# RWKV-7 time mixing with a gated expert layer: values, keys and gate as full-array products, laid out by quarter with DMAs on chip

**Profiler page.** One profiled execution on the slowest core, in us unless ns is written; L12 is line 12 of the kernel. 1 busy time (PEld: TensorE's weight loads), 2 busy tenths in 40 slices (PEclk: granted clock), 3 DMA queues, 4 the chain that ended last, 5 costly groups with the idle time before them and its releaser, 6 DMA issues.

```text
span 474.2 us, 24967 instructions; the slowest of 8 cores (462.0 to 474.2 us)
## 1 busy us (share of the span) xinstructions
PE 383.4 (81%) x11532; PEld 283.1 (60%) x11532; DVE 246.6 (52%) x599; ACT 150.7 (32%) x402; POOL 149.0 (31%) x184
## 2 busy tenths in 40 slices
PE   4576798779879887978899879966987978888994
PEld 3444576656655665756666656654655756666663
DVE  1353866876635556434363567556463544243455
ACT  1205516434430344123412541522224222023322
POOL 1020523443152306330633162514333133141121
PEclk9577859979985999697969998998899697899996
DMA  6950000000000000000000000000000000000001
GB/s 139 289 163 23 3 1 26 5 3 3 6 3 3 3 4 5 3 3 4 5 1 4 4 3 3 6 4 4 5 3 4 4 5 4 4 4 4 3 14 35
DMA packets 6296, 9.64 MB, mean 20 GB/s; under 512 B 1904, under 2 KB 4272, under 8 KB 5936
## 3 DMA queue, kind: packets, MB, share of 16 engines
q1 hardware_dynamic: 6192, 8.05, 5.9%
HBM read 7.52 MB, written 0.52 MB: 17 GB/s over the span
## 4 chain that ended last, share of the span: by engine, by line
PE 74%; issue 13%; DVE 6%; ACT 4%; SPq 2%; DMA 1%; DVEq 0%; ACTq 0%
PE ps L536 6%; PE ps L640 5%; PE ps L353 5%; PE ps L360 5%; PE ps L413 4%; PE ps L379 4%; PE ps L436 4%; PE ps L469 4%; PE ps L572 4%; PE ps L580 3%; PE ps L592 3%; PE ps L559 3%; PE ps L550 3%; PE ps L452 2%; PE ps L605 2%
## 5 line engine op out<-in xcount | busy, mean ns | idle before, releaser
L1490 POOL TENSOR_TENSOR bk<-bk,tot 128x512 f32<-128x512 f32 x40 | 54.5, 1363 | 90.0 <-PE ps L536 90.0
L1497 POOL TENSOR_TENSOR dec<-state,tot_chunk 128x128 f32<-128x128 f32 x63 | 31.0, 493 | 134.3 <-DVE state L1870 134.0
L536 PE MATMUL ps<-bk,ar 64*32 64x32 f32 x3200 | 40.5, 201 | 18.7 <-issue 13.9
L1870 DVE TENSOR_TENSOR state<-dec,ps 128x128 f32<-128x128 f32 x63 | 17.8, 282 | 62.1 <-PE ps L640 61.7
L536 PEld LDWEIGHTS ps<-bk,ar 64*32 64x32 f32 x3200 | 35.7, 112 | 23.7 <-issue 23.1
L1083 ACT ACTIVATE pp<-ps 128x64 f32<-128x64 f32 x64 | 14.2, 222 | 110.8 <-PE ps L580 110.4
L1693 DVE SCALAR_TENSOR_TENSOR mtmp<-ps,prm,dx 128x256 f32<-128x256 f32 x72 | 30.9, 475 | 17.0 <-PE ps L413 17.0
L1082 ACT ACT_TABLE_LOAD x21 | 26.9, 1283 | 32.5 <-PE ps L390 15.0
L1827 DVE TENSOR_TENSOR ar<-ar,tot 128x256 f32<-128x256 f32 (+1 forms) x40 | 24.9, 621 | 22.8 <-PE ps L536 22.7
L1815 DVE COPY_PREDICATED gq<-c_mask_g,ps 128x256 f32<-128x256 int32 (+1 forms) x40 | 26.1, 652 | 19.5 <-PE ps L536 17.6
L1083 ACT ACTIVATE zs<-ps 128x64 f32<-128x64 f32 x64 | 14.3, 223 | 67.7 <-PE ps L605 67.6
(11 more groups left out here) (172 smaller groups left out, 828.2 us busy)
## 6 DMA issues: line engine op xcount, KB each, us to landing
x_in<-x SPq DMA_DIRECT2D x6, 256.0 KB, 4.6
w_wi<-w_wi_dram SPq DMA_DIRECT2D x1, 1024.0 KB, 8.9
w_wo<-w_wo_dram SPq DMA_DIRECT2D x1, 1024.0 KB, 11.6
x_own<-x SPq DMA_DIRECT2D x2, 256.0 KB, 6.3
w_lora_B<-w_lora_B_dram SPq DMA_DIRECT2D x1, 512.0 KB, 10.7
out<-xmt SPq DMA_DIRECT2D x4, 128.0 KB, 1.7
w_kW<-w_kW_dram SPq DMA_DIRECT2D x1, 256.0 KB, 3.7
w_vW<-w_vW_dram SPq DMA_DIRECT2D x1, 256.0 KB, 5.4
```

The source lines that it names most:

```text
L536: last = mm(packed(dst, m), a[half(h), q, g, h // 2, t], left(bk[half(h), :, g, h // 2, t], m), start=True, stop=True)
L1490: tt(v, v, d, ALU.mult).then_inc(S("bk_scaled"), 1)
L1497: tt(dec[:, :, :], state[:, :, :], tot_chunk[steps["chain"] % 2][:, g, :, j].unsqueeze(2).to_broadcast([128, 2, N]), ALU.mult).then_inc(S( ...
```

**Old kernel.**

- median of 3 runs: 472.47 us (470.98 to 478.43)
- profiled execution: 476.13 us
- its span, slowest core (core 2): 474.2 us (the cores: 462.0 to 474.2)
- granted clock of core 2, mean: 0.861 of full speed
- PE busy (matmul): 383.4 us, 81%, 11532 records
- PEld busy (weight load): 283.1 us, 60%
- DVE, ACT, POOL busy: 246.6, 150.7, 149.0 us
- chain that ended last: PE 74%, issue 13%, DVE 6%, ACT 4%, DMA 1%
- ACT table loads: 21, 26.9 us
- DMA packets: 6296, 9.64 MB

**Reference program.**

```python
xn = layernorm(x)                                   # x: 2 x 2048 x 256
dx = shift(xn) - xn
mix = tanh((xn + dx*x_miu) @ x_A)                   # 6 x 32
r_in, w_in, k_in, v_in, a_in, g_in = xn + dx*(lambdas + mix @ x_B)
v = v_in @ vW.T;  r = r_in @ rW.T
g = tanh(g_in @ g_A) @ g_B
w = -softplus(-(w_miu + tanh(w_in @ w_A) @ w_B)) - 0.5
k = normalize(k_in @ kW.T + tanh(k_in @ k_A) @ k_B)  # over all 256 channels
a = 2*sigmoid(a_time + a_in @ a_A @ a_B)
kk = k*exp(min(w/2, 0))
# 4 heads of 64, per token: S is 64 x 64
S = S*exp(w) + (S @ -k) (k*a)^T + v kk^T;   y = S @ r
s = ((groupnorm(y) + (r*k*x_time).sum()*v) * g) @ oW.T
# expert layer: 8 LoRA experts over one dense 256-1024-256 layer, top 2
out = x + s * silu(ffn(xn))
```

**Change tried.** The values product, the gate product and the turning of keys to tokens use all 128 rows and columns of the array: the output has the 128 tokens of a group on the partitions. ScalarE evicts them to new tiles (`v_tokens`, `gate_tokens`, `key_tokens`), and SyncE then copies them with DMAs from SBUF to SBUF into the layout by quarter: 16 DMAs for the values of a tile, 32 for the keys (4 for each chunk), 16 for the gate, each of 32 partitions with two runs of 64 floats. The readers wait for those DMAs. The load of a table set moves from behind the wait for the operand to ahead of it. At the start, `x_B` and tile 1 of x are loaded from ScalarE's queue, the last three loads of x are issued in steps 1 to 3, and the wait for the last group of weights moves from the end of step 1 to the beginning of step 2.

```diff
@@ tensor
-                for j in range(J):
-                    tokens = slice(g * L + j * STEPS, g * L + (j + 1) * STEPS)
-                    for k in range(2):
-                        for h in range(H):
-                            last = mm(FA[quarter(h), (g * J + j) * N:(g * J + j + 1) * N], xd[:, xd_slot(V_), k, tokens],
-                                      w["vW"][:, k, h * N:(h + 1) * N], start=(k == 0), stop=(k == 1))
+                for k in range(2):
+                    last = mm(FA[:, g * C:(g + 1) * C], xd[:, xd_slot(V_), k, g * L:(g + 1) * L], w["vW"][:, k, :],
+                              start=(k == 0), stop=(k == 1))
...
-                for x in range(G * J):
-                    for h in range(H):
-                        last = mm(DOWN[quarter(h), x * N:(x + 1) * N], h_g[:, x * STEPS:(x + 1) * STEPS],
-                                  w["g_B"][:, h * N:(h + 1) * N], start=True, stop=True)
+                for g in range(G):
+                    last = mm(DOWN[:, g * C:(g + 1) * C], h_g[:, g * L:(g + 1) * L], w["g_B"][:, :], start=True, stop=True)
...
-                for j in range(J):
-                    for k in range(2):
-                        for h in range(H):
-                            last = mm(KEY_BANKS[g][quarter(h), (2 * j + k) * N:(2 * j + k + 1) * N],
-                                      bk[half(h), k, g, h // 2, j * STEPS:(j + 1) * STEPS], ident[half(h), half(h)],
-                                      start=True, stop=True)
+                for k in range(2):
+                    for c in range(2):
+                        last = tr(KEY_BANKS[g][:, (2 * k + c) * L:(2 * k + c + 1) * L], bk[:, k, g, c, :], ident[:])
...
-                    wait(pe, "v_done", -1)
+                    pe.wait_ge(v_landed, 16 * J * H * (steps["chain"] + 1))
...
-                if chunk % J == 0:
-                    wait(pe, f"keys{g}_done", 0)
+                pe.wait_ge(keys_landed[chunk], 16 * H * (steps["chain"] + 1))
@@ scalar
-            def A(dst, src, f, **scaling):
-
-                if f not in (ACT.Copy, ACT.Square, ACT.Relu) and (held[0] is None or f not in tables[held[0]]):
+            def table_of(f):
+
+                if held[0] is None or f not in tables[held[0]]:
                     held[0] = next(name for name, made in tables.items() if f in made)
                     nc.scalar.preload_act_table_set(held[0])
+
+            def A(dst, src, f, **scaling):
                 return nc.scalar.activation(dst, src, f, **scaling)
...
             def mixt_e():
+                table_of(ACT.Tanh)
                 wait(act, "mix_mm", 1)
...
+            for dst, src in parts("x_B"):
+                act.dma_start(dst, src).then_inc(loaded_by[1], 16)
+            act.dma_start(x_of(1)[:, :, :], x[1]).then_inc(x_loaded[1], 16)
@@ sync
+            def lay_v():
+                wait(sp, "v_done", 1)
+                if steps["front"] >= 3:
+                    sp.wait_ge(S("inc_mm"), CHUNKS * (steps["front"] - 2))
+                for j in range(J):
+                    for h in range(H):
+                        sp.dma_start(zv[steps["front"] % 3][quarter(h), :, j, :],
+                                     v_tokens[quarter(j), :, h * N:(h + 1) * N]).then_inc(v_landed, 16)
+
+            def lay_keys(chunk):
+                g, j, t = place(chunk)
+                if j == 0:
+                    wait(sp, f"keys{g}_done", 1)
+                    if steps["chain"] > 0:
+                        wait(sp, "inc_mm", 0)
+                for h in range(H):
+                    sp.dma_start(bkt[steps["rec"] % 2][quarter(h), g, j, :, :],
+                                 key_tokens[g][quarter(j), :, h * N:(h + 1) * N]).then_inc(keys_landed[chunk], 16)
...
```

More of the change, by code:

```diff
@@ L111, in program @@
         ident_loaded = ctx.enter_context(nc.semaphore("identity_loaded"))
+        v_landed = ctx.enter_context(nc.semaphore("v_landed"))
+        gate_landed = ctx.enter_context(nc.semaphore("gate_landed"))
+        keys_landed = [ctx.enter_context(nc.semaphore(f"keys_landed_{i}")) for i in range(CHUNKS)]
         loaded_by = [ctx.enter_context(nc.semaphore(f"weights_loaded_{i}")) for i in range(5)]
@@ L199, in program @@
         pp = sb("pp", [128, N])
+        v_tokens = sb("v_tokens", [128, G, C])
+        gate_tokens = sb("gate_tokens", [128, G, C])
+        key_tokens = [sb(f"key_tokens{g}", [128, 2, C]) for g in range(G)]
         bkt = [sb(f"bkt{i}", [128, G, J, 2, N]) for i in range(2)]
@@ L684, in history @@
                     keep_clock(6)
+                if step == 2:
+                    wait_loaded(pe, 4)
+                    pe.wait_ge(zeroed_late, len(ZEROED_LATE))
                 if step in UNITS:
@@ L819, in history @@
                     wait_loaded(pe, 3)
-                    wait_loaded(pe, 4)
-                    pe.wait_ge(zeroed_late, len(ZEROED_LATE))
                 if step in ROUTE_STEP:
@@ L1076, in _ @@
             held = [None]
-            def A(dst, src, f, **scaling):
-                if f not in (ACT.Copy, ACT.Square, ACT.Relu) and (held[0] is None or f not in tables[held[0]]):
+            def table_of(f):
+                if held[0] is None or f not in tables[held[0]]:
                     held[0] = next(name for name, made in tables.items() if f in made)
                     nc.scalar.preload_act_table_set(held[0])
+            def A(dst, src, f, **scaling):
                 return nc.scalar.activation(dst, src, f, **scaling)
             def std(tile):
+                table_of(ACT.Sqrt)
                 act.wait_ge(S("var_done"), LN_INDEX[tile] + 1)
@@ L1100, in exps @@
             def exps(u):
+                table_of(ACT.Exp)
                 act.wait_ge(S("nm1_done"), u + 1)
@@ L1121, in ysg_ @@
             def ysg_(u):
+                table_of(ACT.Sigmoid)
                 act.wait_ge(S("ypre_done"), G * (u + 1))
@@ L1176, in v_e @@
                 wait(act, "v_mm", G)
-                A(zv[steps["front"] % 3][:, :, :, :].rearrange("p g j n -> p (g j n)"), FA, ACT.Copy).then_inc(S("v_done"), 1)
+                if steps["front"]:
+                    act.wait_ge(v_landed, 16 * J * H * steps["front"])
+                A(v_tokens[:, :, :], FA, ACT.Copy).then_inc(S("v_done"), 1)
             def r_e():
@@ L1184, in gate_ @@
                 wait(act, "gate_mm", 1)
-                A(gate[steps["front_own"]][:, :, :], DOWN, ACT.Copy).then_inc(S("gate_done"), 1)
+                if steps["front_own"]:
+                    act.wait_ge(gate_landed, 16 * J * H * steps["front_own"])
+                A(gate_tokens[:, :, :], DOWN, ACT.Copy).then_inc(S("gate_done"), 1)
             def ar0():
@@ L1202, in keys_out @@
                 wait(act, f"keys{g}_mm", 1)
-                wait(act, "inc_mm", 0)
-                A(bkt[steps["rec"] % 2][:, g, :, :, :].rearrange("p j k n -> p (j k n)"), KEY_BANKS[g], ACT.Copy).then_inc(S(f"keys{g}_done"), 1)
+                if steps["rec"]:
+                    for j in range(J):
+                        act.wait_ge(keys_landed[g * J + j], 16 * H * steps["rec"])
+                A(key_tokens[g][:, :, :], KEY_BANKS[g], ACT.Copy).then_inc(S(f"keys{g}_done"), 1)
             def p_out(chunk):
@@ L1892, in group_norm @@
                 need(run(v.tensor_tensor(yn[:, g, :], yn[:, g, :], bv[:, g, :, :].rearrange("p h n -> p (h n)"), ALU.add), f"yn{g}_done"))
-                dve.wait_ge(S("gate_done"), u + 1)
+                dve.wait_ge(gate_landed, 16 * J * H * (u + 1))
                 if u:
@@ L2177, in load @@
                 for k in GROUPS[i]:
-                    for dst, src in parts(k):
+                    for dst, src in parts(k) if k != "x_B" else ():
                         sp.dma_start(dst, src).then_inc(loaded_by[i], 16)
@@ L2184, in load_x @@
                 sp.dma_start(x_of(t)[:, :, :], x[t]).then_inc(x_loaded[t], 16)
-            load_x(0)
+            sp.dma_start(x_of(0)[:, :, :], x[0]).then_inc(x_loaded[0], 16)
             sp.dma_start(ident[:], consts["ident"]).then_inc(ident_loaded, 16)
@@ L2191, in _ @@
             load(2)
-            for t in LN_TILES[1:5]:
+            for t in LN_TILES[2:5]:
                 load_x(t)
@@ L2195, in _ @@
             load(4)
-            for t in LN_TILES[5:]:
-                load_x(t)
+            def lay_v():
+                wait(sp, "v_done", 1)
+                if steps["front"] >= 3:
+                    sp.wait_ge(S("inc_mm"), CHUNKS * (steps["front"] - 2))
+                for j in range(J):
+                    for h in range(H):
+                        sp.dma_start(zv[steps["front"] % 3][quarter(h), :, j, :],
+                                     v_tokens[quarter(j), :, h * N:(h + 1) * N]).then_inc(v_landed, 16)
@@ new lines, in lay_keys, with lay_gate @@
+            def lay_keys(chunk):
[7 more added lines that the diff above has]
+                                 key_tokens[g][quarter(j), :, h * N:(h + 1) * N]).then_inc(keys_landed[chunk], 16)
```

(51 more changed lines are left out.)

**Predicted.** The prediction took TensorE to bound the kernel in every step, busy for 81% of the span. Terms of -8.5 (array), -10 (issue), -4 (table loads) and -1 (clock) took 472.5 to 449 us, range 436 to 463.

**Effect.** Run time went down by 7.4%.

The new kernel takes 437.41 us (434.26 to 437.82) against 472.04 us for the kernel before: ratio 0.926, 95% interval 0.920 to 0.932. It is faster by 34.6 us (the kernel before had one run more by then, which moved its median from 472.47 to 472.04 us). The forecast was 449 us, with 436 to 463 as the range.

The account below looks back on a forecast made before the run.

Parts of the forecast that it names:

- The array time: TensorE: values as full-array products 2.3 us less, keys as full transposes 6.2 us less, gate even; together 8.5 us less.
- The issue time: TensorE's idle issue time in front of the changed groups, 11.7 us, should largely go: 10 us less.
- The table loads: Loads of 1.28 us between mixing product and tanh, issued earlier, fall into ScalarE's idle time: 4 us less.
- The clock: Fewer pauses of TensorE should also keep its granted clock up: 1 us less.
- The slack of the DMAs: 48 DMAs a tile have slack: keys leave PSUM some 10 us before the next step's first increment, values a whole step.
- The way to a slower kernel: About 25,000 small relayout packets hinder instruction fetches, first-chunk keys land late; issue grows 3 us a step: about 476 us.

**Why the prediction was right, and where its terms were off.**

**The main cause.** PE waits for its own instructions, and the change takes 18% of PE's products, and of their instructions, away. PE's idle time called issue, averaged over the cores, is 46.1 us of 467.4 before the change and 29.9 us of 431.1 after it, and it is 16.2 of the 36.3 us gained. That it is instruction fetch is shown by the packets: 322 of 324 such pauses before, and 207 of 207 after, end 1.1 to 1.7 us after the end of a 16 KB packet of PE's instruction queue, and no two packets start less than 3.24 us apart. With the values, keys and gate put back to products by quarter, and all else as in the new kernel, it took 466.54 us (ratio to the kernel before 0.978 against 0.926): 23.1 us more by the means of the cores, with 20.4 us more of issue and 8.9 us more of array work. The other 13.2 us of the 36.3 are the earlier table loads and the start. Read from the traces of the two kernels alone, the rest of the gain is about 7.5 us of array work (8.2 less for the keys, 1.0 less for the values, 1 to 2 more elsewhere), about 6 us less lost to the lower clock (half-clock time is the time at a granted clock of 0.5), 5.0 us of waits for ScalarE and 6.4 us of waits at the start, less 5.4 us of other waits for VectorE that grew. The parts of the clock and of the pauses also depend on where the packet boundaries fall: with 64 and with 128 instructions added in an idle wait the new kernel has 25.7 and 27.2 us of issue in place of 29.9 to 31.4. The kernel before was not tried so, but its 46.1 us are far above all of these.

**The array time** was forecast as 8.5 us less, from the key product for the values (2.3) and from the transposes of x for the keys (6.2). Measured at full clock it was about 7.5 in all, 1.0 for the values and 8.2 for the keys. The total was nearly right; the keys were worth more and the values less.

**The issue time** was forecast as 10 us less, from the 11.7 us that stood in front of the values and the keys. It fell by 16.2. That fewer instructions mean less issue time was right; that the pauses belong to the groups in front of which they stand was not, and so the term was too small. Issue in front of the products of the inverse with the state (`pp,tinvt`), which the change leaves alone, fell from 5.9 to 0.2 us by the means of the cores, and in front of the Gram products (`bk,ar`) it rose from 13.4 to 16.5. With the values alone put back, 8.3 us of issue came back and only 1.9 us of it stood in front of the values on the slowest core.

**The table loads** were forecast as 4 us, because PE has other work beside them. This is the step that failed most: with the loads alone put back behind the waits, and the same instructions of PE in the same order, the kernel took 454.5 us, about 14 us more than the new kernel by ratio (0.954 against 0.921 to 0.926). PE was idle 10.8 us longer and half-clock time rose by 10.7 us. The load delays not only the tanh but the recurrence's copy behind it in ScalarE's order: PE waited 3.8 us for that copy on the slowest core and not at all in the new kernel. The 5.0 us of such waits in the kernel before are therefore less than what the loads cost.

**The clock** was taken as 1 us less; half-clock time fell from 115.3 to 93.3 us and the loss to it by about 6 us.

**The start** was left out of the sum. The first mixing product starts at 17.1 us in place of 21.4 by the means of the cores: tile 1 of x now comes on a second queue and `x_B` no longer stands in the first one.

**The slack of the DMAs** was right: PE's waits for a landing come to 0.3 us a core in the new kernel. With 64 instructions added they are 1.8 us, so the slack is not wide. The way to a slower kernel, small packets in the way of instruction fetches and keys that land late, did not come: the median instruction packet took 1.00 us before and 1.06 us after, over all cores, though 33,000 more packets ran beside them (25,000 were forecast).

The terms said 23.5 us and 34.6 came; the range held it with 1.4 us to spare. The terms for issue, tables and clock were too small and one for the start was missing. That the time lies inside the range is in part luck: with the same work and 64 instructions more in an idle wait it was 424.36 us, below the range.

**What to carry to other kernels.**

Where small products follow each other closely, count instructions as well as array time: set the idle time called issue beside the packets of the instruction queue, and where pauses end a fixed time after a packet, fewer and larger products can pay even at nearly equal array time. A table load belongs ahead of the wait on an engine that also carries a recurrence's copies, as its delay goes to every instruction behind it. And before a variant of such a kernel is judged by a few per cent, try it with some instructions added in an idle stretch at the start: 64 of them moved this one by 3.3%.

**What the runs showed that was not expected.**

- Sixteen tiny products in an idle wait at the start made the kernel faster by 14.5 us (438.84 to 424.36 us), with the same work. Issue time fell by 5.7 us and half-clock time by 28.7 us.
- The keys by quarter cost 8 us more work than as transposes and no time (436.25 us, ratio 0.920 against 0.921). So a single part put back tells little here when it changes the number of PE's instructions: moving the boundaries alone is worth up to 14.5 us.
- Open is how large the gain of the three products is with boundaries at their best in both kernels, what the gate alone gives, and what the start alone gives; none was run.
